# Head pairs of attention taken two at a time in a new PSUM layout, and another reciprocal root in the layer norm

### What is the reference?

```python
def layernorm(x, g, b):
    return (x - mean(x)) * rsqrt(var(x) + 1e-5) * g + b

def attention(x, ctx, Wq, Wk, Wv, Wo, bo):        # 16 heads of 64
    q, k, v = x @ Wq, ctx @ Wk, ctx @ Wv          # inner size 1024
    attn = softmax(q @ k.T * 64 ** -0.5)          # for each head, 128 x 128
    return (attn @ v) @ Wo + bo

# L0: x += attention(h1, h1); x += attention(h2, ctx); x += ff(h3)       h = layernorm(x)
# L1: x = layernorm(x + attention with 8 heads of 256 and a mask)
# L2: x += attention(h, ctx)
# L3: x += attention(h1, h1); x += attention(h2, ctx); x += ff(h3)
# ff(h) = (u * gelu(gate)) @ Wo + bo, where u, gate = split(h @ Wp + bp)
```

### Which lines change?

The attention layers' loop runs over doubles d = 0 to 5 rather than steps s = 0 to 11. In a double TensorE takes the scores of pairs 2d and 2d + 1, the weighings of pairs 2d - 4 and 2d - 3, then the projections of pairs 2d + 2 and 2d + 3, the transposes of pairs 2d - 2 and 2d - 1, the value products of the self layers, and the output products of pairs 2d - 4 and 2d - 3. `psT` and `psM` become one tensor of two banks, `psTM`, and scores of two pairs stand side by side in one two-bank tensor for pairs 2 to 7. From pair 2 on the maxima of two pairs are one instruction over 128 x 1024, and for the weighed values of pairs 0 to 5 the rounding and its low part are one instruction for two pairs. QK has four slots rather than three. In the layer norm the three Newton steps become one third-order step (three products) and one Newton step (two). Removed blocks of more than eight lines are left out below; they stand in the kernel above.

```diff
-NEWTON_C = [0.0, 0.0, 0.0, 1.0]
-for _n in (2, 1, 0):
-    NEWTON_C[_n] = -abs(NEWTON_C[_n + 1] / 2) ** (1 / 3) * (1 if NEWTON_C[_n + 1] > 0 else -1)
-
-MAGIC = float(0x5F3759DF) + np.log2(abs(NEWTON_C[0])) * 2 ** 23 - (2.0 ** 31 if NEWTON_C[0] < 0 else 0.0)
+RSQRT_C1 = -0.5 ** (1 / 3)
+RSQRT_C0 = -abs(0.375 * RSQRT_C1) ** 0.2
+MAGIC = float(0x5F3759DF) + np.log2(abs(RSQRT_C0)) * 2 ** 23 - 2.0 ** 31
...
+DOUBLES = PAIRS // 2 + 2
+VALUES_AT = [(0, 0), (1, 0), (0, 1), (1, 1)]
...
-        psT = ctx.enter_context(nc.psum_tensor("psT", [P, 512], F32))
-        psM = ctx.enter_context(nc.psum_tensor("psM", [P, B, D], F32))
+        psTM = ctx.enter_context(nc.psum_tensor("psTM", [P, 2, 512], F32))
+        psT = psTM[:, 0, :]
+        psM = psTM[:, 1, :].rearrange("p (b n) -> p b n", b=B)
...
+        score_tiles = [psS[0], psS[1], psTM, psTM, psS[1], psS[1], psS[0], psS[0]]
+        score_at = [0, 0, 0, GT, 0, GT, 0, GT]
         def head_scores_of(ph, s, h):
             if KIND[ph] == L1:
                 return psS[s % 2][:, 0, h * P:(h + 1) * P]
-            return psS[s % 2][:, h // 2, (h % 2) * P:(h % 2 + 1) * P]
+            at = score_at[s] + (h % 2) * P
+            return score_tiles[s][:, h // 2, at:at + P]
+        def negmax_of(ph, s, h):
+            if KIND[ph] == L1:
+                return negmax[:, s % RING * 4 + h:s % RING * 4 + h + 1]
+            at = s // 2 % 2 * 8 + h // 2 * 4 + s % 2 * 2 + h % 2
+            return negmax[:, at:at + 1]
         def turned_bank(ph, s):
-            if KIND[ph] != L1 and s + LAG >= PAIRS:
-                return psS[(s + LAG) % 2][:, 0, :]
-            return psT[:, :]
+            if KIND[ph] == L1:
+                return psT[:, :]
+            return psS[1 if s in (4, 5) else 0][:, s % 2, :]
         def weighed_bank(ph, s):
             if KIND[ph] == L1:
                 return psS[s % 2][:, 1, :]
-            if s + LAG < PAIRS:
-                return psS[(s + LAG + 1) % 2][:, 1, GT:2 * GT]
-            return psS[(s + LAG) % 2][:, 1, 0:GT] if s < PAIRS - 1 else psT[:, 0:GT]
+            return psS[1][:, 0, 0:GT] if s == PAIRS - 1 else psT[:, s % 2 * GT:(s % 2 + 1) * GT]
...
+            def attention(ph):
+                base = STEP_BASE[ph]
+                for d in range(DOUBLES + 1):
+                    if 1 <= d <= 4:
+                        normalise(ph, 2 * d - 2)
+                    if 1 <= d <= 3:
+                        normalise(ph, 2 * d - 1)
+                    if d == 4:
+                        pool.wait_ge(p_ready, quad(ph, PAIRS - 1) + 1)
+                    low_parts(base + 2 * d - 1)
+                    if d < DOUBLES:
+                        low_parts(base + 2 * d)
+                    if d == 2:
+                        add_bias(ph)
...
+            def round_two(ph, n):
+                act.wait_ge(pv_full, o_use(ph, n + 1) + 1)
+                act.activation(OH[:, n:n + 2, :], psT.rearrange("p (s n) -> p s n", s=2), ACT.Copy).then_inc(o_hi, 2)
...
-                if KIND[ph] == SELF and ph:
-                    drain_v(ph, 0, 0, USE_AT[("V", ph, 0, 0)])
                 if ph:
                     round_units(base)
-                for s in range(PAIRS + LAG + 1):
-                    if PAIRS + LAG - 2 <= s < PAIRS + LAG:
-                        drain_early(ph, s - PAIRS - LAG + 2)
-                    if LAG <= s < PAIRS + LAG:
-                        round_o(ph, s - LAG)
-                    if ph == 0 and s == 5:
+                for d in range(DOUBLES):
+                    if 2 <= d <= 4:
+                        round_two(ph, 2 * d - 4)
+                    if d == 4:
+                        drain_early(ph, 0)
+                        drain_early(ph, 1)
+                    if d == 5:
+                        round_o(ph, PAIRS - 2)
+                        round_o(ph, PAIRS - 1)
+                    if ph == 0 and d == 2:
                         round_context()
-                    if s < PAIRS:
-                        exps(ph, s)
-                    if s == PAIRS and KIND[ph + 1] == FF:
+                    if d < 4:
+                        exps(ph, 2 * d)
+                        exps(ph, 2 * d + 1)
+                    if d == 4 and KIND[ph + 1] == FF:
                         load_table(ACT.Gelu)
-                    if KIND[ph] == SELF and s in value_steps(ph):
-                        drain_v(ph, *value_steps(ph)[s], USE_AT[("V", ph, *value_steps(ph)[s])])
-                    if s == PAIRS + LAG:
+                    if KIND[ph] == SELF and d < 4:
+                        drain_v(ph, *VALUES_AT[d], USE_AT[("V", ph, *VALUES_AT[d])])
+                    if d == DOUBLES - 1:
                         drain_early(ph, 2)
                         layer_end(ph)
-                    round_units(base + 1 + s)
+                    round_units(base + 1 + 2 * d)
+                    round_units(base + 2 + 2 * d)
...
+                def times_square(k, b):
+                    y = newton_y[:, k, b:b + 1]
+                    dve.wait_ge(ln_step, done[b])
+                    done[b] = link(dve.tensor_scalar(newton_u[:, 2 * k, b:b + 1], y, y, var_eps[:, b:b + 1],
+                                                     ALU.mult, ALU.mult))
+                def product(to, u, add, factor, b):
+                    dve.wait_ge(ln_step, done[b])
+                    done[b] = link(dve.tensor_scalar(to, u, add, factor, ALU.add, ALU.mult))
+                for b in range(B):
+                    times_square(0, b)
+                for b in range(B):
+                    u = newton_u[:, 0, b:b + 1]
+                    product(newton_u[:, 1, b:b + 1], u, -10 / 3 * RSQRT_C0 ** 2, u, b)
+                for b in range(B):
+                    product(newton_y[:, 1, b:b + 1], newton_u[:, 1, b:b + 1], 5 * RSQRT_C0 ** 4, newton_y[:, 0, b:b + 1], b)
+                for b in range(B):
+                    times_square(1, b)
+                for b in range(B):
+                    product(last[:, b:b + 1], newton_u[:, 2, b:b + 1], -3 * RSQRT_C1 ** 2, newton_y[:, 1, b:b + 1], b)
...
+            def maxima_of_two(ph, s):
+                dve.wait_ge(s_full, quad(ph, s + 1) + 1)
+                heads = score_tiles[s][:, :, :].rearrange("p e (h n) -> p e h n", n=P)
+                at = s // 2 % 2 * 8
+                dve.reduce_max(negmax[:, at:at + 8].rearrange("p (e h) -> p e h", e=2), heads, AX_X,
+                               negate=True).then_inc(max_ready, 2)
...
+            def low_two(ph, n):
+                dve.wait_ge(o_hi, o_use(ph, n + 1) + 1)
+                dve.tensor_tensor(OL[:, n:n + 2, :], psT.rearrange("p (s n) -> p s n", s=2), OH[:, n:n + 2, :].bitcast(F32),
+                                  ALU.subtract).then_inc(o_lo, 2)
...
             def attention(ph):
+                drain_pair(ph, 0)
+                drain_pair(ph, 1)
+                maxima(ph, 0)
+                maxima(ph, 1)
+                drain_pair(ph, 2)
+                drain_pair(ph, 3)
+                reciprocals(ph, 0)
+                low_parts(STEP_BASE[ph])
+                low_parts(STEP_BASE[ph] + 1)
+                maxima_of_two(ph, 2)
+                reciprocals(ph, 1)
+                drain_pair(ph, 4)
+                drain_pair(ph, 5)
+                reciprocals(ph, 2)
+                drain_turned(ph, 0)
+                drain_turned(ph, 1)
+                low_parts(STEP_BASE[ph] + 2)
+                low_parts(STEP_BASE[ph] + 3)
+                maxima_of_two(ph, 4)
+                reciprocals(ph, 3)
+                if ph == 0:
+                    split_context()
+                drain_pair(ph, 6)
+                low_two(ph, 0)
+                drain_pair(ph, 7)
+                reciprocals(ph, 4)
+                drain_turned(ph, 2)
+                drain_turned(ph, 3)
+                reciprocals(ph, 5)
+                maxima_of_two(ph, 6)
+                low_two(ph, 2)
+                drain_turned(ph, 4)
+                reciprocals(ph, 6)
+                drain_turned(ph, 5)
+                reciprocals(ph, 7)
+                normalise(ph, 7)
+                low_two(ph, 4)
+                drain_turned(ph, 6)
+                drain_turned(ph, 7)
+                low_o(ph, 6)
+                low_o(ph, 7)
                 layer_end(ph)
...
             def scores(ph, s):
-                scores_free(ph, s)
-                if s > LAG:
-
-                    pe.wait_ge(o_lo, o_use(ph, s - LAG - 1) + 1)
+                if s == 0 and quad(ph, 0):
+                    pe.wait_ge(exp_done, quad(ph, 0))
+                    pe.wait_ge(pt_ready, quad(ph, 0))
+                if s == 4:
+                    pe.wait_ge(exp_done, quad(ph, 1) + 1)
+                if s == 6:
+                    pe.wait_ge(pt_ready, quad(ph, 3) + 1)
                 pe.wait_ge(*drained(USE_AT[("QK", ph, s)]))
                 for b in range(B):
                     for e in range(2):
                         part = slice(e * HD, (e + 1) * HD)
```

(148 more changed lines are left out.)

6 lines of the change are left out of this document (2 added, 4 removed).

### What did one profiled run look like?

One profiled execution on the slowest core, in us unless ns is written; L12 is line 12 of the kernel. 1 busy time (PEld: TensorE's weight loads), 2 busy tenths in 40 slices (PEclk: granted clock), 3 DMA queues, 4 the chain that ended last, 5 costly groups with the idle time before them and its releaser, 6 DMA issues.

```text
span 322.5 us, 6526 instructions; the slowest of 8 cores (316.3 to 322.5 us)
## 1 busy us (share of the span) xinstructions
PE 305.2 (95%) x2464; PEld 270.9 (84%) x2464; DVE 186.2 (58%) x500; ACT 200.2 (62%) x572; POOL 203.5 (63%) x118
## 2 busy tenths in 40 slices
PE   6999699999999999999999899999999989999896
PEld 6887598977889998899999778788878867878895
DVE  4665255477656444156446977675465576766543
ACT  1685567458875984865563569744966746883231
POOL 0469585706985599598884059893599571887000
PEclk9799879999999999999999999999999999999999
DMA  6996954840347186657446021454444260000001
GB/s 128 288 278 158 257 169 67 172 89 2 97 140 219 32 197 202 209 121 219 143 130 196 1 66 45 145 152 123 127 130 132 67 196 2 1 2 0 2 0 35
DMA packets 27631, 38.21 MB, mean 118 GB/s; under 512 B 2512, under 2 KB 16720, under 8 KB 27472
## 3 DMA queue, kind: packets, MB, share of 16 engines
q1 hardware_dynamic: 27456, 37.77, 43.4%
q10 hardware_dynamic: 144, 0.02, 0.0%
HBM read 37.52 MB, written 0.26 MB: 117 GB/s over the span
## 4 chain that ended last, share of the span: by engine, by line
PE 66%; POOL 14%; DVE 11%; DMA 3%; issue 3%; ACT 2%; SPq 0%; DVEq 0%; ACTq 0%
PE psG L922 11%; PE psG L924 9%; PE psG L923 9%; POOL WL L473 7%; PE psM L922 5%; POOL Pr L480 5%; PE psS L1077 4%; PE psM L924 4%; PE psM L923 4%; PE psS L1049 4%; DMA raw<-in_L_xattn_a_Wk 3%; PE psT L1065 2%; PE psS L1181 2%; DVE PT L765 2%; PE psS L1065 2%
## 5 line engine op out<-in xcount | busy, mean ns | idle before, releaser
L473 POOL TENSOR_TENSOR WL<-raw,WH 128x1024 fp32r<-128x1024 f32 (+1 forms) x66 | 155.4, 2372 | 56.4 <-ACT WH L517 46.9
L517 ACT ACTIVATE WH<-raw 128x1024 fp32r<-128x1024 f32 x68 | 71.6, 1062 | 16.3 <-DMA raw<-in_L_xattn_a_Wk 9.8
L542 ACT ACTIVATE Pr<-psS,negmax 128x128 f32<-128x128 f32 x176 | 62.0, 370 | 10.6 <-DVE negmax L748 10.3
L480 POOL TENSOR_TENSOR Pr<-Pr,rsum 128x512 f32<-128x512 f32 x39 | 40.4, 1040 | 35.5 <-DVE rsum L753 35.5
L922 PE MATMUL psG<-hTh,WH 128*128 128x256 f32 x192 | 58.6, 305 | 0.1
L923 PE MATMUL psG<-hTl,WH 128*128 128x256 f32 x192 | 54.7, 285 | 0.0
L924 PE MATMUL psG<-hTh,WL 128*128 128x256 f32 x192 | 54.7, 285 | 0.0
L922 PE MATMUL psM<-WH,OH 128*128 128x256 f32 x144 | 44.4, 308 | 0.1
L769 DVE TENSOR_SCALAR QK<-psG 128x512 f32<-128x512 f32 (+1 forms) x48 | 26.7, 557 | 26.2 <-PE psG L924 24.0
L922 PEld LDWEIGHTS psG<-hTh,WH 128*128 128x128 f32 x192 | 37.0, 193 | 4.7 <-issue 2.4
L923 PE MATMUL psM<-WL,OH 128*128 128x256 f32 x144 | 40.6, 282 | 0.0
(11 more groups left out here) (104 smaller groups left out, 590.6 us busy)
## 6 DMA issues: line engine op xcount, KB each, us to landing
raw<-in_L_xattn_Wq SPq DMA_DIRECT2D x10, 512.0 KB, 4.7
raw<-in_L_xattn_Wo SPq DMA_DIRECT2D x10, 512.0 KB, 4.4
raw<-in_L_xattn_a_Wq SPq DMA_DIRECT2D x4, 512.0 KB, 10.0
raw<-in_L_xattn_a_Wo SPq DMA_DIRECT2D x4, 512.0 KB, 8.0
raw<-in_L_xattn_Wk SPq DMA_DIRECT2D x8, 256.0 KB, 3.8
raw<-in_L_xattn_Wk SPq DMA_DIRECT2D x16, 128.0 KB, 4.6
raw<-in_L_xattn_ff_Wp SPq DMA_DIRECT2D x8, 256.0 KB, 3.9
raw<-in_L_xattn_Wv SPq DMA_DIRECT2D x8, 256.0 KB, 3.4
```

Source lines behind the costliest of these rows:

```text
L473: pool.tensor_tensor(WL[:, i % SLOTS, part], raw[:, i % RAWS, part], WH[:, i % SLOTS, part].bitcast(F32), ALU.subtract).then_inc(lo_done[" ...
L480: pool.tensor_tensor(p4, p4, rsum[:, s % RING, :].unsqueeze(2).to_broadcast([P, 4, P]), ALU.mult).then_inc(p_ready, 1)
L517: act.activation(WH[:, i % SLOTS, :], raw[:, i % RAWS, :], ACT.Copy).then_inc(hi_done, 1)
L542: ins = act.activation(Pr[:, s % RING, h * P:(h + 1) * P], head_scores_of(ph, s, h), ACT.Exp, bias=negmax[:, s % RING, h:h + 1], accum_out ...
```

### How long did it take before?

| | before |
|---|---|
| median of 3 runs | 325.07 us |
| profiled execution, its own time | 324.28 us |
| its span (slowest core) | 322.5 us |
| spans of the eight cores | 316.3 to 322.5 us |
| granted TensorE clock, mean of each core | 0.984 to 1.000 |
| busy: PE, PEld, DVE, ACT, POOL | 95%, 84%, 58%, 62%, 63% |
| chain that ended last: PE, POOL, DVE, DMA, issue, ACT | 66%, 14%, 11%, 3%, 3%, 2% |

### What did the forecast say?

The prediction took TensorE, busy 95% of the span, to bound the kernel. From 325.1 us it took 5.0 (returns) and 1.8 (norms), added 4.6 (latency) and took 1.5 (merging): 321.4 us, range 315 to 328.

### What happened to the run time?

The edit cost 2.0% of the run time.

The changed kernel takes 331.1 us (median of 4 runs, 330.98 to 332.19) against 324.88 us before (4 runs, 323.66 to 325.65): ratio 1.0202, 95% interval 1.0164 to 1.0241. It is slower, by 6.2 us. The forecast was 321.4 us, with 315 to 328 as its range. A median is over all executions of a kernel; a ratio leaves out those in which the cores of one die showed a lower granted clock than the others, and where the text gives a difference between two experiments, it is taken between their ratios.

What follows compares the result with a forecast made beforehand.

Steps and rivals of the forecast that it cites:

- TensorE bounds the kernel, and its busy share hides losses: Whole kernel: TensorE is busy 95% of the span and is the path, but slow returns to full-array products hide in that share.
- Five returns less from half-array work in each attention layer, 5.0 us in sum: Five attention layers: returns to full-array products fall from about 11 to 6 a layer, 0.20 us each, saving 5.0 us.
- The norm's root, 0.36 us in five of eight norms, 1.8 us: Layer norms between layers: a shorter reciprocal root saves 0.36 us each, five of eight taken as exposed, 1.8 us saved.
- Latency in the tails of the two cross layers without early products, 4.6 us back: Tails of two cross layers: last transposes wait for two pairs' joint softmax, one 2.3 us wait each, 4.6 us lost.
- Merged maxima and roundings, a gain of 1.5 us: Attention layers: maxima and roundings merged into joint instructions return about 1.5 us of the expected latency loss.
- Nothing forecast for layers 0 and 2: Layer 0 and feed-forward layer 2: the forecast sum has no term for weight-unit rounding there.
- The way to slower: Cross and self layers: two pairs' softmax no longer hides, eight waits cost 18.4 us, giving 336.7 us; slower by over 1%: 0.19.

### Why was the prediction wrong?

The forecast was 321.4 us, faster; the kernel took 331.1 us against 324.88 us. The main cause is the place that the rewritten loops gave to three kinds of work in the in-order queues of ScalarE and GpSimd. TensorE, which is the limit, waits behind them, on the slowest core for 7.9 us in layer 0, 3.3 and 2.9 us in layers 4 and 6 and 2.1 us in layer 2, with matmuls at half the clock behind the first three gaps. Moving them, with every product, every pair's softmax and the PSUM layout left as they are, brings the kernel from a ratio of 1.0202 to 0.9711 of the kernel before. All but the last of these moves bring it to 0.9922; the last one, in layer 0, also takes away a wait that the old loop had. The new root, worth 0.9887 by itself, is in all these kernels.

- **TensorE bounds the kernel, and its busy share hides losses.** Right, and it held against the forecast too: after the change it stood 7.9 us in layer 0 and 3.3 us in layer 4, and half-clock matmuls counted as busy. The Trainium skill has the rule (Trainium Kernel Development and Optimization, Performance Expectations): the busy time of pipelined matmuls is a bad measure of how near the limit a kernel is. This case agrees: the 4 us at 1.2 GHz behind the gap of layer 4 count as 100% busy, with 22 matmuls where there had been 36.
- **Five returns less from half-array work in each attention layer, 5.0 us in sum.** The mechanism is there, at 0.32 against 0.12 us a return in both traces, and the Trainium skill names it (TensorEngine Tiling (Array Packing), Key Properties): a change of tiling mode drains TensorE. By the starts of the matmuls, one group of sixteen weighing matmuls holds up the next product 0.14 us less than two of eight do, and the product behind a return follows 0.11 us late; a return saved is so worth about 0.25 us, and the price was about right. As an effect on the kernel, though, the term was too large. With the queue places mended, the layers after layer 0 with 16 heads came out at 36.8, 35.1, 44.8 and 35.0 us, where the old loop with the same new root had 38.6, 35.2, 45.5 and 35.1: 1.8, 0.1, 0.7 and 0.1 us, against 1.0 us forecast for each. The cross layers without early products give next to nothing. TensorE's waits for GpSimd's multiplications in the 16-head layers are 5.4 us in sum over the changed kernel and over the mended one, against 2.0 us before, and it is likely, though no run takes these waits away, that they take back what the returns save. The forecast counted returns as if no wait took their place.
- **The norm's root, 0.36 us in five of eight norms, 1.8 us.** Right in mechanism; with it alone layers 1 to 7 gave 2.1 us, and the whole kernel took 319.48 against 323.25 us; the rest of that lies in layer 0, where cores and executions differ.
- **Latency in the tails of the two cross layers without early products, 4.6 us back.** Right in place, wrong in mechanism and size, and this is a step that failed. The forecast took the wait for the joint softmax of two pairs (ScalarE's 2.3 us for a pair). The last transposes did wait for both pairs, but not for ScalarE: the trace shows the softmax done 0.8 us before TensorE ran dry, and GpSimd in two weight splits, 4.71 us, which the loop now bunches ahead of pair 6's multiplication. The gap was 3.3 us, and behind it, on the slowest core, the clock stood at 1.2 GHz for matmuls that took 5.6 us instead of 2.9 us. Layers 4 and 6 lost up to 3.9 and 3.5 us. With the multiplication first and the second split held back they lost nothing, with the softmax as joint as ever. The kernel with all but the last of the moves took 0.9922 of the time before.
- **Merged maxima and roundings, a gain of 1.5 us.** No run takes this term by itself. VectorE's busy time fell by 8.6 us, 3.2 us of it by the new root, and ScalarE's by 2.3 us; whatever it gave is in the 2.7 us that the four 16-head layers above gained in sum.
- **Nothing forecast for layers 0 and 2.** This is the other step that failed: the sum had no term for the weight units that ScalarE rounds in the same loop. Its double steps round two units at a time. At the end of layer 1 the first of the two slipped behind the layer's end, and the feed-forward layer went from 25.2 to 27.5 us; moved back, on top of the early multiplication of pair 6, 3.3 us of the whole came back. In layer 0 ScalarE sits 7.2 us in a wait for a weight DMA, with the draining of the context behind it, and the new order makes TensorE need that bank earlier: it worked 4.1 us of the stretch from 28 to 40 us on the slowest core. With the context drained before that wait, and the other moves in place, the kernel took 6.8 us less. The old loop had that wait too, at less cost (TensorE worked 9.2 us of that stretch), so that this move gives more than the change had taken in layer 0: 2 us in the mean of the cores.
- **The way to slower** was forecast as eight waits for the softmax, to 336.7 us. The kernel did become slower, to 331.1 us, but the waits that came were others.

### What carries over to other kernels?

When a loop over steps becomes one over double steps, list for every in-order engine what now stands ahead of each piece that another engine waits for: a background job that sat between two such pieces slips ahead of both, one that was done just before a layer's end slips behind it, and a wait for a late DMA holds up all that is queued behind it. A gap of 3 us on TensorE cost its length here and up to 2.7 us more in matmuls at the lower clock, on some cores and not on others, so closing it was worth delaying background work for. Where the cores differ in their first layer, compare the layers' times over all cores before the time of the whole.

### What did the runs show that was not expected?

VectorE's multiplication of two SBUF operands, 128x512, takes 0.69 us alone and took 2.40 to 2.82 us when a GpSimd split was running, because it ended only after the split. GpSimd multiplied pair 6 before the split in both of two kernels; keeping it idle for 1.2 us after that, until VectorE had multiplied pair 7, brought layer 4 from between 36.4 and 38.9 us to 35.1 to 35.2 us on all cores.

The slowest core's layer 0 is 6.6 us longer than the fastest one's in the changed kernel (63.1 against 56.5 us) and 6.3 us in the kernel before, though all cores run one program: their weight DMAs land at different times. With the one rounding moved the spread was 2.8 us (52.7 to 55.5).
